# A selective-scan layer with a mixture of experts: the first block's side work gets places of its own

### What is the reference?

```python
def _mamba_forward(x, W_in, conv_w, conv_b, W_x, W_dt, b_dt, A_log, D, W_out):
    x_and_res = x @ W_in.T
    xp, res = jnp.split(x_and_res, 2, axis=-1)
    xc = jnp.swapaxes(xp, 1, 2)
    xc = jax.lax.conv_general_dilated(xc, conv_w, window_strides=(1,), padding=[(D_CONV - 1, 0)],
                                      dimension_numbers=('NCH', 'OIH', 'NCH'), feature_group_count=D_INNER)
    xc = jax.nn.silu(jnp.swapaxes(xc + conv_b[None, :, None], 1, 2))
    ssm = xc @ W_x.T
    B, C, dt = ssm[..., :D_STATE], ssm[..., D_STATE:2 * D_STATE], ssm[..., 2 * D_STATE:]
    dt = jax.nn.softplus(dt @ W_dt.T + b_dt)
    A = -jnp.exp(A_log)
    def step(h, inp):
        xt, dt_t, B_t, C_t = inp
        h = jnp.exp(A[None, None, :] * dt_t[:, :, None]) * h + dt_t[:, :, None] * B_t[:, None, :] * xt[:, :, None]
        return (h, jnp.einsum('bed,bd->be', h, C_t) + D * xt)
    h0 = jnp.zeros((b, D_INNER, D_STATE), dtype=x.dtype)
    _, ys = jax.lax.scan(step, h0, xs)        # xs: xc, dt, B, C with the sequence first
    return jax.nn.silu(jnp.swapaxes(ys, 0, 1) + res) @ W_out.T

x = _layernorm(x + mamba(x)); x = _layernorm(x + experts(x))
```

### Which lines change?

Four tables are added for block 0 alone, and block 0 reads its places from them. Nearly all entries are those of the common tables. Three things differ: the first tap of chunk 2 of block 1 stands behind scan (0, 3) and no longer behind scan (0, 2); the addition of the halo stands at GpSimd's place (1, 1), ahead of state 1's first product by C, and no longer between state 1's two products; and ScalarE loads silu's table, in block 0 alone, ahead of the waits that precede silu. Work, sizes and buffers stay the same.

```diff
--- before.py
+++ after.py
@@ -148,6 +148,30 @@
            'rstds': (11, 1),
            'first_sends': ((12, 1), (14, 0), (14, 2), (15, 1)),
            'last_sends': ((0, 0), (1, 3), (1, 3), (1, 3))}
+PE_FIRST = {'ssm': ((3, 0), (3, 2), (3, 3), (4, 0)),
+            'z': (5, 0),
+            'btok': (5, 3),
+            'zc': ((8, 3), (9, 2), (9, 3), (10, 3)),
+            'ut': ((13, 0), (13, 1), (13, 3), (14, 1)),
+            'gate': ((5, 0), (5, 1), (5, 2), (5, 3), (6, 0), (7, 2), (8, 3), (9, 0)),
+            'skip': ((9, 2), (11, 0), (12, 3), (15, 3)),
+            'in': (((11, 1), (11, 3)), ((12, 0), (12, 1)), ((15, 0), (15, 0)), ((15, 2), (15, 3)))}
+DVE_FIRST = {'low_size': (4, 1),
+             'inputs': ((10, 1), (11, 2)),
+             'add_sizes': ((9, 0), (9, 1), (10, 1), (11, 0)),
+             'taps': (((11, 3), (11, 3), (12, 2)), ((13, 3), (14, 3), (15, 0)), ((15, 1), (15, 3), (15, 3)),
+                      ((17, 0), (17, 1), (17, 2))),
+             'first_taps': ((0, 3), (0, 3), (1, 0), (1, 1), (1, 2), (1, 3))}
+ACT_FIRST = {'ssm_out': (3, 0),
+             'z_part': ((4, 1), (5, 0), (6, 3), (7, 1)),
+             'size_exp': (7, 5),
+             'size_log': (7, 5),
+             'xp': ((12, 1), (13, 0), (14, 5), (17, 1)),
+             'ut_out': ((13, 4), (13, 5), (14, 0), (14, 0)),
+             'btok': (5, 1),
+             'silu': (1, 5),
+             'first_xp': (0, 4)}
+POOL_FIRST = {'halo_fix': (1, 1)}
 SP_AT = {'x_tok': 6, 'store': 13, 'x_t': 7}
 PE_LAST = {'turn0': (0, 0),
            'turn1': (4, 1),
@@ -247,11 +271,16 @@
 
 def bank_counts():
 
-    place = {u: PE_AT[u] for u in ("turn0", "turn1", "logits", "ranks", "z", "btok")}
-    place.update(out0=PE_AT["out0"][0], out1=PE_AT["out1"][0], ssm=PE_AT["ssm"][0], z2=PE_AT["z"])
-    place.update({f"zc{c}": PE_AT["zc"][c] for c in range(EC)})
-    place.update({f"ut{j}": PE_AT["ut"][j] for j in range(TT)})
-    place.update({f"in{c}": PE_AT["in"][c][0] for c in range(EC)})
+
+    def places(own):
+        own = {**PE_AT, **own}
+        place = {u: own[u] for u in ("turn0", "turn1", "logits", "ranks", "z", "btok")}
+        place.update(out0=own["out0"][0], out1=own["out1"][0], ssm=own["ssm"][0], z2=own["z"])
+        place.update({f"zc{c}": own["zc"][c] for c in range(EC)})
+        place.update({f"ut{j}": own["ut"][j] for j in range(TT)})
+        place.update({f"in{c}": own["in"][c][0] for c in range(EC)})
+        return place
+    place, first = places({}), places(PE_FIRST)
     last = {u: PE_LAST[u] for u in ("turn0", "turn1", "logits", "ranks")}
     last.update(out0=PE_LAST["out0"][0], out1=PE_LAST["out1"][0])
     again = {"turn0": PE_LAST["turn_again"][0], "turn1": PE_LAST["turn_again"][1],
@@ -270,7 +299,7 @@
             for _, u, b in sorted(both, key=lambda x: x[0]):
                 fill(u, b)
         elif i != BLOCKS:
-            for u in (sorted(BANK_OF, key=place.get) if i >= 0 else BANK_OF):
+            for u in (sorted(BANK_OF, key=(first if i == 0 else place).get) if i >= 0 else BANK_OF):
                 fill(u, i + BLOCK_OF[u])
     return count
 
@@ -631,7 +660,6 @@
 
 
         SUM_AT = SUM_FINE or [7 + k + max(0, 10 - k // 7) for k in range(4 * STATE)]
-        FIRST_TAPS = {(0, 2): (2, 1), (0, 3): (2, 2), (1, 0): (2, 3), (1, 1): (3, 1), (1, 2): (3, 2), (1, 3): (3, 3)}
 
         @block.tensor
         def _(pe):
@@ -861,7 +889,7 @@
                     end()
                     return
 
-                A = PE_LAST if i == BLOCKS - 1 else PE_AT
+                A = PE_LAST if i == BLOCKS - 1 else PE_FIRST if i == 0 else PE_AT
 
                 def between(n, q):
                     at = (n, q)
@@ -1017,6 +1045,8 @@
                         .then_inc(xp_done, 1)
 
                 def silu():
+                    if f == 1:
+                        nc.scalar.preload_act_table_set("silu_and_others")
                     wait_freed(act, "in2", f)
                     wait_freed(act, "in3", f)
                     if f % 2 == 1:
@@ -1196,7 +1226,7 @@
                     scale(1)
                     decays(1)
                     return
-                A = ACT_LAST if i == BLOCKS - 1 else ACT_AT
+                A = ACT_LAST if i == BLOCKS - 1 else ACT_FIRST if i == 0 else ACT_AT
                 for n in range(STATE):
                     g = STATE * i + n
                     if i == 0 and n == 0:
@@ -1204,7 +1234,7 @@
 
                     def side(sub):
                         at = (n, sub)
-                        if i == 0 and at == (0, 4):
+                        if i == 0 and at == A["first_xp"]:
                             xp_out(1, 3)
                         if back and at == A["yt_copy"]:
                             yt_copy()
@@ -1223,11 +1253,14 @@
                             for j, when in enumerate(A["ut_out"]):
                                 if at == when:
                                     ut_out(j)
-                        for c, (m, when) in enumerate(ACT_AT["xp"]):
-                            if early and at == (m, when):
-                                xp_out(e, c)
-                            if front and f >= 2 and at == (m - STATE, when):
-                                xp_out(f, c)
+                        if early:
+                            for c, when in enumerate(A["xp"]):
+                                if at == when:
+                                    xp_out(e, c)
+                        if front and f >= 2:
+                            for c, (m, when) in enumerate((ACT_FIRST if f == 2 else ACT_AT)["xp"]):
+                                if at == (m - STATE, when):
+                                    xp_out(f, c)
                         if at == A["silu"]:
                             if i == 0:
                                 silu()
@@ -1514,7 +1547,7 @@
                         for k in range(1, TAPS):
                             tap(e, c, k)
                     return
-                A = DVE_LAST if i == BLOCKS - 1 else DVE_AT
+                A = DVE_LAST if i == BLOCKS - 1 else DVE_FIRST if i == 0 else DVE_AT
                 for n in range(STATE):
                     for q in range(4):
                         at = (n, q)
@@ -1525,12 +1558,12 @@
                                 if at == when:
                                     product(m, half)
                         if front:
-                            if at == DVE_AT["low_size"]:
+                            if at == A["low_size"]:
                                 low_size()
-                            for c, when in enumerate(DVE_AT["add_sizes"]):
+                            for c, when in enumerate(A["add_sizes"]):
                                 if at == when:
                                     add_sizes(c)
-                            for half, when in enumerate(DVE_AT["inputs"]):
+                            for half, when in enumerate(A["inputs"]):
                                 if at == when:
                                     inputs(half)
                         if back:
@@ -1550,12 +1583,16 @@
                                 router_invert()
                             if at == A["place"]:
                                 router_place()
-                        for c, whens in enumerate(DVE_AT["taps"]):
-                            for k, (m, when) in enumerate(whens):
-                                if early and at == (m, when) and (e >= 2 or c < 2):
-                                    tap(e, c, k + 1)
-                                if f >= 2 and front and at == (m - STATE, when):
-                                    tap(f, c, k + 1)
+                        if early:
+                            for c, whens in enumerate(A["taps"]):
+                                for k, when in enumerate(whens):
+                                    if at == when and (e >= 2 or c < 2):
+                                        tap(e, c, k + 1)
+                        if front and f >= 2:
+                            for c, whens in enumerate((DVE_FIRST if f == 2 else DVE_AT)["taps"]):
+                                for k, (m, when) in enumerate(whens):
+                                    if at == (m - STATE, when):
+                                        tap(f, c, k + 1)
                         if i == BLOCKS - 1:
                             if at == A["pick_again"]:
                                 router_pick(r)
@@ -1567,8 +1604,10 @@
                                 router_invert(r)
                             if at == A["place_again"]:
                                 router_place(r)
-                        if i == 0 and at in FIRST_TAPS:
-                            tap(1, *FIRST_TAPS[at])
+                        if i == 0:
+                            for m, when in enumerate(A["first_taps"]):
+                                if at == when:
+                                    tap(1, 2 + m // 3, 1 + m % 3)
             links = [0]
 
             def link(ins):
```

(5 more changed lines are left out.)

### What does the profiler show before the change?

One profiled execution on the slowest core, in us unless ns is written; L12 is line 12 of the kernel. 1 busy time (PEld: TensorE's weight loads), 2 busy tenths in 40 slices (PEclk: granted clock), 3 DMA queues, 4 the chain that ended last, 5 costly groups with the idle time before them and its releaser, 6 DMA issues. The chain is left out here.

```text
span 1404.0 us, 28840 instructions
## 1 busy us (share of the span) xinstructions
PE 1280.7 (91%) x8807; PEld 1089.2 (78%) x8808; DVE 1100.1 (78%) x1835; ACT 994.1 (71%) x1364; POOL 1055.9 (75%) x921
## 2 busy tenths in 40 slices
PE   5799899999999999999997995699999999999990
PEld 2477788788778787877886884599999999999980
DVE  6879989899899899899798896666655666566654
ACT  6899999999989999999999864243334333443344
POOL 3488799799989999999999997455555555555545
PEclk9799999999999999999999997799999999999995
DMA  8532132132232232332322337424555723522216
GB/s 280 180 92 80 57 120 81 57 121 84 79 112 88 83 120 74 106 109 81 98 80 88 109 99 271 114 43 116 121 156 148 208 41 66 148 41 41 34 21 247
DMA packets 91017, 150.75 MB, mean 107 GB/s; under 512 B 10892, under 2 KB 43276, under 8 KB 90928
## 3 DMA queue, kind: packets, MB, share of 16 engines
q1 hardware_dynamic: 73216, 121.24, 26.9%
q0 software_dynamic: 16704, 27.29, 9.8%
q10 hardware_dynamic: 1008, 1.07, 0.3%
HBM read 100.79 MB, written 48.78 MB: 107 GB/s over the span
## 5 line engine op out<-in xcount | busy, mean ns | idle before, releaser
L1644 POOL TENSOR_TENSOR arena<-arena 128x1024 f32<-128x1024 f32 x253 | 602.5, 2397 | 7.7 <-DVE arena L1290 1.5
L648 PEld LDWEIGHTS d_ps<-ident,arena 128*128 128x128 f32 x2048 | 242.5, 143 | 150.5 <-issue 67.1
L648 PE MATMUL d_ps<-ident,arena 128*128 128x128 f32 x2048 | 318.8, 279 | 40.2 <-DVE arena L1290 34.0
L967 ACT ACTIVATE arena<-u_tok,b_tok 128x512 f32<-128x512 f32 x508 | 329.9, 713 | 14.0 <-PE d_ps L648 12.0
L1290 DVE TENSOR_TENSOR_SCAN arena<-arena,carry,d_ps 128x512 f32<-128x512 f32 x256 | 312.6, 1263 | 24.7 <-PE d_ps L648 22.1
L1290 DVE TENSOR_TENSOR_SCAN arena<-arena,d_ps 128x512 f32<-128x512 f32 x256 | 298.7, 1205 | 30.9 <-PE d_ps L648 25.7
L2038 ACT ACTIVATE h_t<-ht_ps 128x512 f32<-128x512 f32 x142 | 84.5, 595 | 281.7 <-PE ht_ps L2093 281.7
L661 PE MATMUL y_ps<-ident,arena 128*128 128x128 f32 x2048 | 277.8, 274 | 3.6 <-POOL arena L1644 2.9
L983 ACT ACTIVATE arena<-dt,neg_a 128x2048 f32<-128x2048 f32 x127 | 253.2, 1994 | 0.6 <-DVE arena L1290 0.6
L661 PEld LDWEIGHTS y_ps<-ident,arena 128*128 128x128 f32 x2048 | 235.3, 142 | 5.0 <-POOL arena L1644 4.0
L2078 PE MATMUL h_ps<-arena,xg_t 128*128 x852 | 218.3, 405 | 1.3 <-DVE xg_t L2170 1.3
(11 more groups left out here) (231 smaller groups left out, 1550.5 us busy)
## 6 DMA issues: line engine op xcount, KB each, us to landing
arena<-c_rows SPq DMA_DIRECT2D x128, 256.0 KB, 3.3
arena<-weight_parts SPq DMA_DIRECT2D x20, 1024.0 KB, 5.7
weight_parts<-arena SPq DMA_DIRECT2D x64, 256.0 KB, 3.6
xg<-expert_rows POOLq DMA_DIRECT2D x71, 130.0 KB, 2.4
arena<-in_pieces SPq DMA_DIRECT2D x16, 512.0 KB, 8.7
arena<-in_pieces SPq DMA_DIRECT2D x64, 128.0 KB, 3.4
expert_out<-arena SPq DMA_DIRECT2D x1, 4224.0 KB, 15.3
weight_parts<-arena SPq DMA_DIRECT2D x4, 1024.0 KB, 4.6
```

Of the source, the lines that this page charges most:

```text
L648: last = nc.tensor.matmul(d_ps[:, c % 2, j * P:(j + 1) * P], ub[:, g % U_RING, j, c * P:(c + 1) * P], t.ident[:], start=True, stop=True, i ...
L967: nc.scalar.activation(ub[:, g % U_RING, j, :], u_tok[:, j, :], ACT.Identity, scale=b_tok[:, b % 2, j, n:n + 1]).then_inc(scaled, 1)
L1644: nc.gpsimd.tensor_tensor(h[:, g % H_RING, lo:hi, :], h[:, g % H_RING, lo:hi, :], c_row[:, g % C_RING:g % C_RING + 1, :].broadcast_to([P, ...
```

### What were the times without the change?

| what | value |
|---|---|
| time, median of 3 runs | 1405.8 us (1405.22 to 1406.02) |
| the profiled execution: time, span | 1405.61 us, 1404.0 us |
| TensorE busy (matmuls) | 1280.7 us, 91% |
| VectorE busy | 1100.1 us, 78% |
| GpSimd busy | 1055.9 us, 75% |
| ScalarE busy | 994.1 us, 71% |

### What was expected?

Block 0 between 44 and 62 us was taken as a chain, not a busy engine; 1.8 us by TensorE's turn, 2.3 at most by ScalarE's, taken as 2.0, possibly some tenths more: 1403.8 us, 8 in 10 between 1402.2 and 1405.8.

### Did it help?

New time over old: 0.9959, so close to no change.

The changed kernel takes 1399.61 us (median of 6 runs, 1397.48 to 1403.51) against 1405.99 us (6 runs, 1405.22 to 1410.31). The ratio is 0.9959, 95% interval 0.9947 to 0.9972: 5.8 us less by the ratio, with 3.9 to 7.4 us as the interval; the two medians differ by 6.4 us. The profiled execution is the slowest of the six, 1403.51 us with a span of 1401.9 us, only 2.1 us less than the span before. The lead is therefore followed through the trace step by step.

The account below looks back on a forecast made before the run.

Parts of the forecast that it names:

- a chain of waits: Block 0, 44 to 62 us: VectorE waits 0.93 us, ScalarE 2.27 us plus a 1.28 us load, TensorE 0.88 us.
- TensorE's turn: Block 0: the projection, behind a turned input ending at 60.98 us, starts near 60.1 us, 1.77 us earlier; 1.8 us saved.
- ScalarE's silu: Block 0: with the table load waiting only for ScalarE's decay, silu starts at 57.53 us, 2.28 us earlier; 2.3 at most.
- the half-clock stretch of TensorE: Block 0: some 15 us at half clock, possibly shortened by some tenths of a us beyond the 2.0 us taken.
- nothing later has a fixed time: After block 0: ScalarE is busy 10.00 of 10 us at full clock, so what is won should be kept.
- The low bound of 1402.2 us: Whole kernel: lower end of the range given 8 times in 10, up to 1405.8 us.
- the threshold of 2.8 us: Whole kernel: gain needed to be faster by over 0.2%, more than the summed saving; chance 0.25.
- a chance of 0.69 for no change: Whole kernel: chance 0.69 that the time stays within 0.2% of the kernel before.
- The forecast way to a slower result: TensorE's half-clock stretch lasts 2 to 3 us longer, or later blocks' waits fall less well: 1407 us; chance of slower 0.06.

### Why was the prediction wrong: the waits came off as forecast, the half-clock time was priced too low?

**What holds block 0 back.** While block 0 is scanned, the convolution of block 1 is finished. The prediction read this as a chain of waits: VectorE waits for the input of a tap (one term of the convolution), GpSimd adds the halo (the columns that reach back into block 0) only behind a product, ScalarE loads silu's table only behind the halo, and TensorE waits for silu before it projects to B, C and dt. It forecast the halo at 55.4 us, silu at 57.53 and the projection at 60.1; they started at 55.33, 57.41 and 59.74 us.

**What the moves save.** It put them at 1.8 us by TensorE's turn and at 2.3 us at most by ScalarE's silu, and took 2.0 us. Counted from the block's first scan the projection is 1.98 us earlier and silu 2.25 us. With the tap's move alone the projection was 0.65 us earlier; with halo and load moved but not the tap 0.84 us; with tap and load 1.93 us; with tap and halo 1.98 us. So the tap is needed, and of the other two either one: moved ahead, the load covers the wait for the halo, and with the halo moved the load has no wait ahead of it at all.

**The term that was mis-sized.** The prediction allowed the half-clock stretch of TensorE "some tenths" of shortening and took no more than 2.0 us in all. It put that stretch at some 15 us; in the traces it fell from 17.1 to 13.7 us. With it the copy that waits for the four projections came 6.93 us after their start, where it had come 8.26 us after it, and 7.95 us in a second trace of the kernel before: 1.3 or 1.0 us more. The lead at the end of the block is therefore 3.3 us (3.0 against the second trace), not 2.0. Over all traces the distance from projection to copy goes with the stretch: 8.26 and 7.95 us at 17.1 us of half clock, 6.63 to 7.55 us in the four traces with 13.7 us, 6.04 us with 10.2 us, 5.67 us with none. The trace with none is of the kernel before with useless transposes put into TensorE's gaps and nothing of the change: the granted clock was 1.00 from 50 to 70 us, block 1 began 2.3 us earlier from the block's start and the kernel took 1403.6 us against 1405.6.

**What comes later.** With 3.3 us in place of 2.0 the forecast would have been 1402.7 us, still inside the range; the measured 1399.61 us is not. So the second step to fail is the one behind the sum: the prediction said that nothing later has a fixed time and that the lead would be kept. From 70 to 343 us it is kept to 0.04 us. But the clock is no part of the program's order: 3.4 us stretches at half clock fall in the later blocks, and where they fall sets what they cost. One at 371 us cost the kernel before 3.1 us, and a second trace of it has one at the same place; the changed kernel has none there and lost 1.7 us at 469 us. That is how the lead became 5.2 us at the last scan. Whether the shift of the later stretches belongs to the change in general isn't settled. The interval of the time, 3.9 to 7.4 us, asks for more than the 3.3 us that block 0 shows in this trace, but not for more than it can give: the schedule without the table load ahead, which agrees with the whole change in silu and projection to 0.01 us, led by 4.2 us in block 1, with 10.2 us at half clock. Its time had a ratio of 0.9973 (0.9956 to 0.9990), which holds 3.3 us too, and ten runs of the unedited kernel spread over 5.8 us. In whole runs the time goes with the granted clock: of the changed kernel's six the slowest, 1403.51 us, had 0.963 and the two fastest, 1398.74 and 1397.48 us, had 0.970; 23 runs of the unedited kernel had 0.962 to 0.967.

**The main cause of the outcome.** It is block 0: 2.0 us by shorter waits ahead of the projection and 1.3 us that go with TensorE back at full clock sooner, together 3.3 of the 5.8 us. Of the other 2.5 us the traces show 1.7 us by the last scan, from later half-clock stretches at other, cheaper places, and the profiled run of the changed kernel, its slowest, loses 3.1 us again at its end. That the change moves these stretches is argued, not shown, and where its faster runs win the rest stays open.

**Range and chances.** The low bound of 1402.2 us rested on the same sum: 2.0 us and little on top. With 3.3 us from block 0 the threshold of 2.8 us is passed, so a chance of 0.69 for no change was too high. The forecast way to a slower result was a longer half-clock stretch through TensorE's earlier work; in block 0 the stretch became shorter.

On the table load, the Trainium skill (ScalarE: Activation LUTs, "What ACT_TABLE_LOAD costs") gives about 1.28 us for the load and a further 1.38 us of drain for each switch. The load of 1.28 us agrees with this trace (58.52 to 59.80 us before); the drain doesn't show here, silu starts at 59.81 us, and the measurement decides.

### What carries over to other kernels?

Where one engine's turn is gated by a chain over four engines, follow the chain link by link and ask of each move what else ends at the same time: two moves here covered for each other, and each was worth nothing once the other was there. Where the stretch that gets shorter is one in which TensorE runs at half clock, price the clock too: compare how long the same group of matmuls takes in a stretch at 0.50 and in one at 1.00, and put the difference in the sum and in the range. And follow a lead through the trace by the same instruction in each block before a total is explained, since stretches at half clock far away can add to it or take from it as much as the change itself.

### What did the runs show of the hardware?

- Transposes alone held the clock: in the kernel with useless transposes, TensorE did nothing but transposes in float32 from 46.8 to 63.97 us, with gaps of up to 1.65 us, and was granted 1.00 throughout, where it fell to 0.50 at 50.5 us with the drives alone. The Trainium skill (TensorE: Matmul & The Clock Gate, "Part 4: PE-mode transpose") says that transposes don't count as work of TensorE in the same way and that the full clock isn't reached in them; this run shows otherwise for float32 ones.
- A half-clock stretch of 3.4 us costs what it meets. By the scans before and after it, one at 371 us cost 3.1 us (1.7 us at once and 1.4 us at a wait some 35 us later), one at 271 us and those near 470 us 1.7 us, one at 615 us in the kernel with useless transposes 3.8 us, and one at 105 us in the kernel without the tap's move nothing. TensorE was busy 15.00 of 15 us around the one at 371 and around the one at 469 us.
- The same order of instructions can run at half clock for 10.2 or 13.7 us in block 0, and two traces of one kernel had 6.8 and 13.7 us of it before block 0. The first scan came 1.8 us later in the second, but not for that: the changed kernel had 13.7 us there too and its first scan at 40.34 us. The Trainium skill (TensorE: Matmul & The Clock Gate, "What's actually happening") says that the number of half-clock matmuls at a kernel's start varies from run to run; these traces agree in that the half-clock time ahead of block 0, 6.8 and 13.7 us, varies too.
